# Causal attention: the spreads of chunks 2 and 3 in seven lots between the rows of the maxima

## The diff under test

The two batches of chunks 2 and 3 are cut into seven lots, and one lot is issued behind the rows of each of the groups 0 to 6. In the list, 1 is the batch of keys and 2 that of queries; then come the terms (two transfers each), and whether the two transfers of ones go with them. The lots have 4, 4, 4, 2, 2, 6 and 6 transfers. The number of transfers, their sizes and the waits of the readers stay as they were; the full attentions are not changed.

```diff
@@ -740,17 +740,20 @@
         def batch_of(w, pair, c):
             return next(n for n, jobs in enumerate(batches) for v, j0, j1, t0, t1 in jobs if v == w and j0 <= pair < j1 and t0 <= CHUNK * c < t1)
 
-        def sp_batch(sp, n):
+
+        LOTS = [(1, (0, 1), False), (1, (2, 3), False), (1, (4, 5), False), (2, (0,), False), (1, (), True), (2, (1, 2, 3), False), (2, (4, 5), False)]
+
+        def sp_batch(sp, n, terms=range(TERMS), with_ones=True):
             last_chunk = max(job[4] for job in batches[n]) // CHUNK - 1
             sp.wait_ge(s["a1"], 2 * last_chunk + 2)
             sp.wait_ge(s["a2k"], last_chunk + 1)
             sp.wait_ge(s["a2q"], last_chunk + 1)
             for w, j0, j1, t0, t1 in batches[n]:
                 for m, part in enumerate((K_PARTS, Q_PARTS)[w]):
-                    for e in range(2):
+                    for e in range(2 if m in terms else 0):
                         row, src, rows = SLOT * e + DH * m, 2 * DH * j0 + DH * (j1 - j0) * e, DH * (j1 - j0)
                         sp.dma_start(KQ[w][row:row + DH, j0:j1, t0:t1], PA[w][part][src:src + rows, t0:t1]).then_inc(s[f"spread{n}"], 16)
-                if w == 0:
+                if w == 0 and with_ones:
                     for e in range(2):
                         row = SLOT * e + MROW
                         keys_of = kt_[row:row + 3, j0:j1, t0:t1]
@@ -967,7 +970,9 @@
                 sp_batch(sp, 0)
                 for i in range(n_groups):
                     sp_rows(sp, i)
-                    if i + 1 < len(batches):
+                    if causal and i < len(LOTS):
+                        sp_batch(sp, *LOTS[i])
+                    elif not causal and i + 1 < len(batches):
                         sp_batch(sp, i + 1)
                     if causal and i == QUADS:
                         sp_second_weights(sp)
```

## What the kernel has to compute

```python
Q, K, V = (proj(Wq), proj(Wk), proj(Wv))            # 16 heads of width 8
attn = jnp.einsum('bhqd,bhkd->bhqk', Q, K) * SCALE
causal = jnp.tril(jnp.ones((S, S), dtype=bool))     # S = 2048
attn = jnp.where(causal, attn, -jnp.inf)
attn = jax.nn.softmax(attn, axis=-1)
out = jnp.einsum('bhqk,bhkd->bhqd', attn, V)
```

## The kernel as it stood

| what | value |
|---|---|
| median of 3 runs | 2284.18 us (2274.78 to 2286.51) |
| profiled execution | 2284.54 us, span 2282.8 us, mean granted clock 0.944 |
| PE busy | 2034.0 us (89%) |
| DVE busy | 1817.0 us (80%) |
| ACT busy | 1634.6 us (72%) |
| POOL busy | 308.1 us (13%) |
| L834 score matmuls, idle before | 66.7 us, of it 24.1 us until a DMA into `QT` |
| `KT<-AR`, SyncE queue | 36 transfers of 128 KB |
| `QT<-AR`, SyncE queue | 48 transfers of 96 KB (mean), 96 of 6 KB |

### Profiler output for the unedited kernel

The page is one execution under the profiler, slowest core; times in us unless marked ns, Lnnn a source line. Parts: engine busy times, 40 slices in busy tenths (PEclk is TensorE's granted clock), DMA queues, the critical chain, the costliest instruction groups (busy, mean ns, idle before and its releaser), DMA issues. The chain is left out here.

```text
span 2282.8 us, 37099 instructions
## 1 busy us (share of the span) xinstructions
PE 2034.0 (89%) x13815; PEld 687.2 (30%) x13815; DVE 1817.0 (80%) x2255; ACT 1634.6 (72%) x3314; POOL 308.1 (13%) x559
## 2 busy tenths in 40 slices
PE   7589899887999999999988968679999999999886
PEld 3222222231222222222236735312222222222375
DVE  6488889739999999999923468599999999998333
ACT  5377788773888888888873423448888888888533
POOL 2121110123000000000013244400000000000122
PEclk9699999997999999999997979879999999999888
DMA  4310000003100000000011100140000000001011
GB/s 101 55 43 2 2 2 1 2 1 54 25 2 1 1 1 1 1 1 1 1 43 50 38 5 0 18 55 8 2 1 2 1 1 1 1 1 38 6 57 54
DMA packets 42230, 39.04 MB, mean 17 GB/s; under 512 B 6085, under 2 KB 34850, under 8 KB 42066
## 3 DMA queue, kind: packets, MB, share of 16 engines
q1 hardware_dynamic: 40018, 32.63, 6.8%
q0 software_dynamic: 2048, 4.20, 0.6%
HBM read 14.52 MB, written 7.86 MB: 10 GB/s over the span
## 5 line engine op out<-in xcount | busy, mean ns | idle before, releaser
L886 DVE TENSOR_REDUCE MX<-PS 128x2 f32<-128x1024 f32 (+2 forms) x1344 | 1526.9, 1180 | 121.6 <-PE PS L814 78.1
L944 ACT ACTIVATE AR<-PS 128x512 f32<-128x512 f32 (+2 forms) x2688 | 1349.0, 590 | 223.9 <-PE PS L834 222.2
L814 PE MATMUL PS<-KT,QT 48*128 48x512 bf16 (+3 forms) x2688 | 846.0, 387 | 54.3 <-DVE MX L886 51.9
L834 PE MATMUL PS<-QT,KT 51*128 51x512 bf16 (+2 forms) x2688 | 802.4, 379 | 66.7 <-DMA QT<-AR 24.1
L847 PE MATMUL PS<-AR,V 128*9 128x512 f32 (+3 forms) x5376 | 689.6, 585 | 3.1 <-ACT AR L944 2.2
L834 PEld LDWEIGHTS PS<-QT,KT 51*128 51x128 bf16 x2688 | 203.3, 94 | 802.0 <-ACT AR L944 646.6
L814 PEld LDWEIGHTS PS<-KT,QT 48*128 48x128 bf16 x2688 | 188.2, 94 | 299.3 <-DVE MX L886 286.2
L847 PEld LDWEIGHTS PS<-AR,V 128*9 128x9 f32 x5376 | 80.1, 88 | 161.7 <-issue 136.5
L905 POOL CAST MP<-NM 128x16 bf16<-128x16 f32 x48 | 9.5, 198 | 744.8 <-DVE NM L893 744.8
L932 POOL TENSOR_TENSOR XH<-AR,RC 128x128 f32<-128x128 f32 x48 | 19.5, 406 | 604.5 <-PE PS L834 480.7
L1493 ACT ACTIVATE AR<-PS,AR 128x128 f32<-128x128 f32 x192 | 54.3, 371 | 41.5 <-PE PS L1545 41.5
(11 more groups left out here) (206 smaller groups left out, 1385.8 us busy)
## 6 DMA issues: line engine op xcount, KB each, us to landing
KT<-AR SPq DMA_DIRECT2D x36, 128.0 KB
QT<-AR SPq DMA_DIRECT2D x48, 96.0 KB
QT<-in_L_ffn_W_dram SPq DMA_DIRECT2D x2, 2048.0 KB, 8.2
AR<-slot_in_dram SPq DMA_DIRECT2D x12, 256.0 KB, 4.1
slot_out_dram<-AR SPq DMA_DIRECT2D x48, 64.0 KB, 1.5
W2S<-in_L_ffn_W_dram SPq DMA_DIRECT2D x8, 256.0 KB, 4.4
slot_in_dram<-AR SPq DMA_DIRECT2D x1, 1536.0 KB, 7.3
QT<-AR SPq DMA_DIRECT2D x96, 6.0 KB
```

The source lines that it names most:

```text
L814: ins = pe.matmul(dst, q, k, start=True, stop=not diagonal)
L834: pe.matmul(dst[:, lo:CHUNK], k, q, start=True, stop=True).then_inc(s["filled"], 1)
L886: dve.tensor_reduce(mx_[:, i % 2, tt, 2 * pair:2 * pair + 2, part], src, AX.X, ALU.max).then_inc(s["max"], 1)
L944: act.activation(dst, bank(bank_of[n])[:, lo:CHUNK], ACT.Exp, scale=SCALE).then_inc(s["drained"], 1)
```

## Expected

TensorE's in-order program was taken to set the pace, stopped by late rows of the maxima. Minus 21 us of waits, minus 1 for the clock, plus 9 before group 8 gave minus 13: 2271 us, range 2260 to 2281.

## On the chip

Run time stayed within half a per cent, down by 0.48%.

| | before | after |
|---|---|---|
| median of 9 runs each | 2283.64 us (2274.05 to 2286.51) | 2269.86 us (2267.74 to 2273.2) |
| ratio, 95% interval | | 0.9952 (0.9937 to 0.9967) |
| span of the profiled execution | 2282.8 us | 2268.2 us |
| mean granted clock | 0.944 | 0.948 |
| L834, after L837: idle until a DMA into `QT`, first 420 us | 22.9 us | 1.4 us |

By the ratio the change makes the kernel 0.48% faster, about 11 us, with 7.5 to 14.4 us inside the interval. The two medians alone are 13.8 us apart; the times of the kernel before spread over 12 us, so the size is known no better than that interval. Lines stand three to five further down after it (L834 is L837, L814 is L817, L857 is L860, L872 is L875).

A forecast was written before the change was run, and what follows sets the result against it.

The forecast's parts named there:

- Both early waits shrink to almost nothing: TensorE's waits before groups 2 and 3, 15.85 and 5.64 us, shrink to 1.37 us or less each: minus 21 us.
- The queue is the cause: Rows of the second and third groups land late behind twelve key and twelve query transfers, some 1.8 us each.
- 1 us from the clock: TensorE restarts less often at the low clock once the early waits shrink: counted as 1 us gained.
- A new wait of about 9 us before group 8: Last six query transfers, issued behind group 6's rows, land some 13 us after the turn; TensorE waits about 9 us.
- The strongest way to the other side: Small lots no faster in total: last six take 20 us, three early rows wait 6 us each; about 2296 us.

## Review

### Why the prediction was right, and where one of its terms was right by accident

The kernel went from 2283.64 to 2269.86 us, ratio 0.9952 (0.9937 to 0.9967); 2271 us was predicted. A gain over 0.5% was held likelier (0.57) than a smaller one (0.36); the measured 0.48% lies just on the smaller side. The main cause: two waits of TensorE, 15.85 and 5.64 us, are gone, and a new wait of 8.42 us takes back part of that. The two early waits were for the rows of the maxima, two small transfers that the first score of each group needs; they stood in one queue behind a whole batch of spreads, the 128 KB transfers that lay out keys and queries. The new wait is for the last lot of query spreads, which the first unit of group 8 (a score made for its maxima) needs.

- **Both early waits shrink to almost nothing: minus 21 us.** Right. With lots of four spreads in front, the first scores of groups 1 and 2 start without waiting. When the keys alone were put back as one batch, the first wait came back with 14.96 us, and the gain was gone (ratio 0.9994).
- **The queue is the cause.** Half of the story. With the batches whole but the two groups' rows on ScalarE's own queue, the waits fell to 4.50 and 3.25 us, not to zero. Place in the queue delays the rows. What is left is put down to the transfer engines that all queues share, which no run isolates, and ScalarE lost 2.27 and 1.66 us to issuing. The change escapes all of this, since the lot ahead is all but done when the rows come: its DMA share was 0.04 from 63 to 64 us, with group 1's rows issued at 63.61, and 0.00 from 75 to 77 us, with group 2's issued at 77.05.
- **1 us from the clock.** Too small in the profiled run, and not a steady term. At the division that closes group 4 the changed kernel was 23.96 us ahead, 2.5 more than the two waits. In a second profile of it the lead was 22.0 us (139.14 against 161.15): there the granted clock was 0.50 between 94 and 98 us, and in the first 1.00. The same code gives or loses 2 us by what clock it is granted. Windows of the first profile and of the second (from:to, length, busy time of PE, PEld, DVE, ACT, POOL, granted clock, DMA share, GB/s):

```profile
94.00:98.00 4.00, 3.16 (x31) 1.44 (x31) 2.44 (x4) 2.62 (x7) 1.10 (x3) 1.00 0.02 4
```

```profile
94.00:98.00 4.00, 3.74 (x21) 0.85 (x18) 2.70 (x3) 1.78 (x4) 0.92 (x2) 0.50 0.02 4
```

  Nor did such a gain show in the times. By its ratio every variant gained less than one trace of it shows in waits saved (of 21.49 us before): the change 11 us of 13.07, and 9.6 us when it was timed again; with all queries on their way by group 5, 18.5 of 21.49; with the rows on ScalarE's queue 5.7 of 13.74; with six transfers last 2.1 of 8.94; with the keys whole 1.4 of 6.53, the last two not clear of zero. Where those 2 to 8 us go was not tested, so here the waits saved overstate the gain.
- **A new wait of about 9 us before group 8, six transfers at 1.8 us and 2 us for issuing the rows.** The place and the size are right (8.42 us), but the size by luck, as errors cancel. The last lot has four transfers, not six: the diff was miscounted, and at 1.8 us each four would have given a wait of about 5 us. But lots are slower than the mean of a long batch: the four took 10.43 us from first issue to the waiting unit, or 2.6 us each, by estimate 2.2 us per lot and 2.07 us per transfer. With six transfers in the last lot the wait was 12.55 us. With the queries on their way by group 5, and nothing behind group 6, the wait vanished and the kernel took 2258.69 us, ratio 0.9919.
- **Nothing was set down for what follows the new wait.** It stops every engine, and TensorE restarts at its lower level (1.2 GHz, a granted clock of 0.50). In windows of the changed kernel:

```profile
144.00:148.00 4.00, 0.26 (x1) 0.00 (x0) 1.22 (x2) 0.60 (x1) 1.24 (x5) 0.93 0.54 75
148.00:152.00 4.00, 0.00 (x0) 0.00 (x0) 0.00 (x0) 0.00 (x0) 0.00 (x0) 0.50 0.38 45
152.00:156.00 4.00, 3.32 (x20) 0.91 (x20) 2.24 (x2) 2.28 (x5) 0.00 (x0) 0.50 0.00 0
156.00:160.00 4.00, 4.00 (x18) 1.04 (x15) 2.47 (x3) 1.84 (x4) 0.00 (x0) 0.50 0.00 0
160.00:164.00 4.00, 3.61 (x32) 1.44 (x31) 1.82 (x3) 3.36 (x7) 0.00 (x0) 0.87 0.00 0
```

  The kernel before went through the same work at 0.60 for a shorter stretch, without having been stopped:

```profile
168.00:172.00 4.00, 2.99 (x24) 0.67 (x23) 3.96 (x5) 3.75 (x8) 1.19 (x5) 0.97 0.00 0
172.00:176.00 4.00, 3.82 (x24) 1.31 (x24) 1.91 (x3) 1.59 (x4) 0.00 (x0) 0.60 0.00 0
176.00:180.00 4.00, 3.21 (x30) 0.83 (x34) 2.53 (x4) 3.41 (x7) 0.00 (x0) 1.00 0.00 0
```

  So the restart itself costs little here: the lead fell by 8.85 us over the group with the wait, 0.43 more than the wait; in the second profile it fell by 8.20 us, less than the wait. A further 2.6 us went by group 13. In the changed kernel the clock was 0.83 from 196 to 206 and from 256 to 266 us, and 1.00 in the kernel before from 190 to 440 us; what brought those dips on was not tested.

The sum of the two profiles then is 21.5 and 2.5 us won, 8.85 and 2.6 us lost, or 12.5 us by group 13. Group 14 won another 1.2 us, with the kernel before at a clock of 0.83 from 450 to 460 us and the changed one at 1.00 from 426 to 446 us, and 13.7 us were left at the end of the causal attention. That is near the 13 us predicted and the 13.8 us between the medians, but above the 11 us of the ratio, and part of it is the clock of two single executions. The strongest way to the other side was that small lots are slow, six of them taking 20 us, with 6 us of wait before each of three early groups. In part it came about: when the last lot had six, it took 14.56 us from first issue to the waiting unit, where 1.8 us each would have been 11. The early waits did not come, because four transfers were through before the next rows were issued.

### What to carry to other kernels

A small transfer that an in-order engine waits for pays for all that lies ahead of it in its queue, so a long batch wants cutting into lots that are done before the next such transfer is issued. But a cut batch ends later: look up the first instruction that waits for its whole count, in the order of the engine's program, and let the last lot go early enough for it. Count a lot's transfers from its list, and price it from a lot of that size (here 2.6 us a transfer in a lot of four), not from the mean of a long batch (1.8 us).

### What the runs showed of the hardware

- However many 128 KB spreads were in flight, the DMA share stayed at 0.51 to 0.57 in windows of 4 us. The rate did not: it was 62 GB/s in the last lot of four (146 to 150 us of the changed kernel), and 71 to 90 GB/s from 66 to 94 us of the kernel before, with the long batches moving; why was not tested. The load of weights showed a share of 1.05 and 297 GB/s (106 to 110 us of the changed kernel). The Trainium skill, "DMA: Bandwidth & Descriptors", section "Why a DMA increments its semaphore by 16 and not by 1", says that a transfer issued by SyncE or ScalarE is split over at most 16 engines, as many as divide the slowest dimensions of both sides. A spread writes 8 partitions from 64, which by that rule is 8 engines of 16, and the share of about half agrees. No run here changed that shape.
- A second queue does not carry a small transfer past a busy batch at once: with the rows of group 1 on ScalarE's queue it was 12.9 us from issue to use, where the one queue had taken 18.7 us, against 2.9 us for group 0's rows on an idle one (first issue at 52.59, first score at 55.51 in the changed kernel).
- The same program is granted different clocks in the same stretch: 1.00 in one profile of the changed kernel and 0.50 in another between 94 and 98 us, worth 2 us of its time.
